# Expert loop of a routed feed-forward layer: first product's bias folded into the weights, PE order changed, output copies shared between two engines

### What is the reference?

```python
def _L1_ffn_ref(x, Wr, br, W1, b1, g1, be1, W2, b2):   # 16 experts, top 2
    x_flat = x.reshape(-1, x.shape[-1])
    probs = softmax(x_flat @ Wr + br)
    topk_w, topk_idx = top_k(probs, 2)
    topk_w = topk_w / sum(topk_w)
    h = einsum('nc,ech->neh', x_flat, W1) + b1
    h = gelu(layernorm(h, g1, be1))                     # exact gelu
    expert_out = einsum('neh,eho->neo', h, W2) + b2
    return sum(take(expert_out, topk_idx) * topk_w)
...
x = x + 0.5 * _L0_ffn_ref(_layernorm(x), ...)
x = x + _L0_attn_ref(_layernorm(x), ...)
x = x + 0.5 * _L0_ffn_ref(_layernorm(x), ...)
x = x + 0.5 * _L1_ffn_ref(_layernorm(x), ...)           # m3
x = x + _L1_attn_ref(_layernorm(x), ...)
x = x + 0.5 * _L1_ffn_ref(_layernorm(x), ...)           # m5
```

### Which lines change?

- The bias b1 is no longer added by a product. POOL forms b1 less row 0 of w1 for each expert during attention, DVE adds that to all 128 rows of w1 before the experts are centred, and DVE adds 1 to the first column of the normalised rows of each half (a row's sum is zero before that, so that the product is x w1 + b1). The product L1191 goes, and so does the splitting of b1 into three bf16 parts.
- The PE order of a step is: turn u, w1 product of u+3, turn of rows u+4, w2 product of u-1 (before: turn u, turn of rows u+4, w1 product of u+3, w2 product of u). At the boundary between the halves one w2 product and the w1 product of group 7 come ahead of the wait for the second half's rows.
- Of the 16 output copies, those of groups 1, 3, 5, 7, 9, 11 and 12 to 15 are made by DVE. The store of group u is issued behind gelu u+2 (before: gelu u+1).
- DVE's pairs of groups are 0 | 1,2 | 3,4 | 5,6 | 7 | 8 | 9,10 | 11,12 | 13,14 | 15 (before: 0 | 1,2 | ... | 13,14 | 15).
- The bias rows (now b2 alone) are gathered behind all 16 sends and loaded behind the fourth load of rows; the second half's turned table and scales are made one step sooner, the scales in another PSUM bank; the gelu table is loaded ahead of the loop.

```diff
+        BY_VECTOR = [g % 2 == 1 or g >= 2 * NGR - 4 for g in range(2 * NGR)]
+        def moe_pool_b1(pool):
+            pool.wait_ge(s_b1w, 32)
+            for i in range(8):
+                pool.wait_ge(a.mpu, turn_at[NO - 2] + 3 * i)
+                two = slice(2 * i, 2 * i + 2)
+                ins = nc.gpsimd.tensor_tensor(r_b1[:, two], r_b1[:, two], r_w10[:, two], ALU.subtract)
+            ins.then_inc(s_b1, 1)
...
@@ moe_vector_slots
             nc.vector.tensor_tensor(r_u, ps[:, bank, 0:P], r_run[:, 8:8 + P], ALU.add).then_inc(m.base, 1)
+            dve.wait_ge(m.n.xl_a, m.n.applied[b] + 1)
+            dve.wait_ge(m.n.xl_v, m.n.applied[b] + 1)
+            first = xl[:, TB * b:TB * (b + 1), 0]
+            yield vs.mark(nc.vector.tensor_scalar(first, first, 1.0, None, ALU.add))
...
@@ moe_pool_send
-                if k == 0:
-                    moe_pool_bias(pool, m)
+            moe_pool_bias(pool, m)
...
@@ hidden(u)
-                    pe.wait_ge(m.brow, 48 * m.turn)
...
-                pe.matmul(ps[:, bank, :], pick[:, g, :], brow[:, m.b, :, 0, :], start=True, stop=False)
                 for j in range(k):
                     ins = pe.matmul(ps[:, bank, j * P:(j + 1) * P], t_xt[:, u % 2, j * P:(j + 1) * P],
-                                    w1[...][:, bass.ds(at[j], P)], start=False, stop=(j == k - 1))
+                                    w1[...][:, bass.ds(at[j], P)], start=True, stop=True)
...
@@ turn(u)
                 pe.wait_ge(t.z, u + 1)
+                if u > u0:
+                    pe.wait_ge(t.ac, u if last - u > 3 else u - 1)
...
@@ out(u)
                 pe.wait_ge(t.ac, u + 1)
+                if g == 0:
+                    pe.wait_ge(m.brow, 48 * m.turn)
-                elif u >= u0 + 1 and u != last - 2:
-                    pe.wait_ge(t.yc, u)
+                if u > u0 and last - u != 3:
+                    wait_out_in(pe, u - 1 if last - u > 2 else u - 2)
...
@@ moe_tensor
             routed(pair[0])
             turn_in(u0)
+            moe_tensor_turn_bases(pe, pair[1])
             for u in range(u0, u0 + LEAD):
                 turn_in(u + 1)
                 hidden(u)
-                between(u - u0)
+                if u == u0 + 1:
+                    moe_tensor_scales(pe, pair[1])
             routed(pair[1])
-            for u in range(u0, last - LEAD):
+            for u in range(u0, last):
                 turn(u)
-                if u + LEAD + 1 < last:
+                if u == u0 + NGR - LEAD:
+                    out(u - 1)
+                    turn_in(u0 + NGR)
+                    turn_in(u0 + NGR + 1)
+                    hidden(u0 + NGR)
+                    continue
+                if u + LEAD < last:
+                    hidden(u + LEAD)
+                if u + LEAD + 1 < last and u + LEAD + 1 != u0 + NGR:
                     turn_in(u + LEAD + 1)
-                hidden(u + LEAD)
-                out(u)
-            turn(last - 3)
-            turn(last - 2)
-            out(last - 3)
-            turn(last - 1)
-            out(last - 2)
+                if u > u0:
+                    out(u - 1)
             out(last - 1)
...
@@ moe_scalar
-            for u in range(u0, last - LEAD):
+            for u in range(u0, last):
                 gelu(u)
-                if u > u0:
-                    store(u - 1)
+                if u > u0 + 1:
+                    store(u - 2)
...
+                if u + LEAD < last:
+                    squares(u + LEAD)
+                if u + LEAD + 1 < last and u + LEAD + 1 != u0 + NGR:
                     rows(u + LEAD + 1)
-                squares(u + LEAD)
-                out_in(u)
+                if u > u0 and not BY_VECTOR[u - 1 - u0]:
+                    out_in(u - 1)
...
@@ moe_vector_tiles
+            starts = [u0] + list(range(u0 + 1, last + 1, 2))
+            starts.insert(NGR // 2 + 1, u0 + NGR)
+            for start, behind_it in zip(starts, starts[1:] + [last + 1]):
+                groups = range(start, behind_it)
                 for v in groups:
                     summed(v)
+                    if v >= u0 + 5 and (v - u0) % 2:
+                        out_in(v - 4)
                 dve.wait_ge(t.sqr, groups[-1] + 1)
                 vs.finish(Chain(rstds(groups[0], groups[-1])))
                 for v in groups:
                     scaled(v)
+            for v in range(last - 3, last + 1):
+                out_in(v)
             behind()
...
@@ vector, last octet of attention
+            vs.step(nc.vector.tensor_tensor(w1[:, :, :], w1[:, :, :], r_b1, ALU.add))
...
@@ scalar
             moe_scalar_gate(act, m3[1])
-            moe_scalar(act, m3, lambda: moe_scalar_scales(act, m3[1]))
+            load_gelu(act)
+            moe_scalar(act, m3)
```

More of the change, by code:

```diff
@@ L82, in build @@
         b2p = sb("b2p", [NE, 3, P], BF16)
-        brow = sb("brow", [24, B, 4, 2, P], BF16)
+        brow = sb("brow", [24, B, 4, P], BF16)
         pick = sb("pick", [24, 8, P], BF16)
@@ L153, in build @@
         s_set = sem("constants_set")
-        s_b1 = sem("b1_parts_ready")
-        s_b1row = sem("b1_rows_loaded")
+        s_b2, s_b2row = sem("b2_parts_ready"), sem("b2_rows_loaded")
+        s_b1w, s_b1 = sem("b1_and_w1_rows_loaded"), sem("b1_less_w1_rows")
         s_clean = sem("rows_cleared")
@@ L927, in build @@
         r_end = arena_f(19520, 32, NE)
-        r_bias = arena_b(20032, 2, 3, P)
+        r_bias = arena_b(20032, 3, P)
+        r_b1, r_w10 = arena_f(16384, NE, P), arena_f(0, NE, P)
         r_tix = [route_f(1692 + b, 1).bitcast(I32) for b in range(B)]
@@ L931, in build @@
         r_tc = route_f(1710, 1)
+        r_gelu = route_f(1711, 1)
         t_xg = arena_f(0, B, NGR, 4, P)
@@ L972, in build, with wait_out_in @@
             z, zt, ac = sem("t_normed"), sem("t_normed_turned"), sem("t_gelu")
-            y, yc = sem("t_out"), sem("t_out_copied")
+            y, yc_a, yc_v = sem("t_out"), sem("t_out_copied_by_scalar"), sem("t_out_copied_by_vector")
             ys = [sem(f"t_out_stored{k}") for k in range(4)]
             yg = [sem(f"t_out_gathered{k}") for k in range(4)]
+        BY_VECTOR = [g % 2 == 1 or g >= 2 * NGR - 4 for g in range(2 * NGR)]
+        def wait_out_in(eng, u):
+            done = (BY_VECTOR * (u // (2 * NGR)) + BY_VECTOR)[:u + 1]
+            if BY_VECTOR[u % (2 * NGR)]:
+                eng.wait_ge(t.yc_v, done.count(True))
+            else:
+                eng.wait_ge(t.yc_a, done.count(False))
+        def moe_pool_b1(pool):
[5 more added lines that the diff above has]
+            ins.then_inc(s_b1, 1)
         def tiles_in(g):
@@ L1004, in moe_tensor_scales @@
         def moe_tensor_scales(pe, m):
-            bank = m.logit_bank
+            bank, at = m.scale_bank, m.scale_at
             pe.wait_ge(m.pick, m.i + 1)
@@ L1089, in moe_scalar_gate, with load_gelu @@
             nc.scalar.activation(d, d, ACT.Tanh, scale=0.5).then_inc(m.gap, 1)
+        def load_gelu(act):
+            nc.scalar.activation(r_gelu, cc("ones")[:, 0:1], ACT.Gelu)
         def moe_scalar_scales(act, m):
             act.wait_ge(m.gs, m.i + 1)
-            nc.scalar.activation(r_sel[m.b].rearrange("p a b -> p (a b)"), ps[:, m.logit_bank, 256:320], ACT.Copy)\
+            nc.scalar.activation(r_sel[m.b].rearrange("p a b -> p (a b)"), ps[:, m.scale_bank, m.scale_at:m.scale_at + 64], ACT.Copy)\
                 .then_inc(m.gsel, 1)
@@ L1158, in moe_sync, with moe_tensor @@
             for m in pair:
-                moe_sync_bias(sp, m)
                 for g in range(NGR):
                     moe_sync_load(sp, m, g)
-        def moe_tensor(pe, pair, between):
+                    if g == NGR // 2 - 1:
+                        moe_sync_bias(sp, m)
+        def moe_tensor(pe, pair):
             u0 = NGR * pair[0].i
@@ L1190, in hidden @@
                 bank = HIDDEN_BANKS[u % 4]
-                pe.matmul(ps[:, bank, :], pick[:, g, :], brow[:, m.b, :, 0, :], start=True, stop=False)
                 for j in range(k):
                     ins = pe.matmul(ps[:, bank, j * P:(j + 1) * P], t_xt[:, u % 2, j * P:(j + 1) * P],
-                                    w1[:, :, :].rearrange("c e f -> c (e f)")[:, bass.ds(at[j], P)], start=False, stop=(j == k - 1))
+                                    w1[:, :, :].rearrange("c e f -> c (e f)")[:, bass.ds(at[j], P)], start=True, stop=True)
                 ins.then_inc(t.h, 1)
@@ L1207, in out @@
                 pe.wait_ge(t.ac, u + 1)
+                if g == 0:
+                    pe.wait_ge(m.brow, 48 * m.turn)
                 bank = out_bank(last - u)
-                if u == last - 1:
-                    pe.wait_ge(t.yc, u - 1)
-                elif u >= u0 + 1 and u != last - 2:
-                    pe.wait_ge(t.yc, u)
+                if u > u0 and last - u != 3:
+                    wait_out_in(pe, u - 1 if last - u > 2 else u - 2)
                 regs, at = where.pop(u)
```

(103 more changed lines are left out.)

29 lines of the change are left out of this document (9 added, 20 removed).

### What did one profiled run look like?

The page is one execution under the profiler, slowest core; times in us unless marked ns, Lnnn a source line. Parts: engine busy times, 40 slices in busy tenths (PEclk is TensorE's granted clock), DMA queues, the critical chain, the costliest instruction groups (busy, mean ns, idle before and its releaser), DMA issues.

```text
span 628.0 us, 9473 instructions
## 1 busy us (share of the span) xinstructions
PE 511.1 (81%) x3030; PEld 272.3 (43%) x3033; DVE 484.0 (77%) x1373; ACT 327.2 (52%) x645; POOL 142.4 (23%) x188
## 2 busy tenths in 40 slices
PE   7586979989999999899485899886797686899800
PEld 3352322322222232244252677674555354777600
DVE  5998988897888998776987666788788858666822
ACT  2345446865667676698231678745233102678700
POOL 3000020000000000000075702654000072713645
PEclk9986959998999999999887899979698977799965
DMA  5006500028733100000134385421000015273432
GB/s 200 2 1 152 94 2 0 18 67 150 209 105 106 30 3 2 1 2 4 38 138 137 107 252 170 132 65 34 2 2 1 3 55 151 69 215 87 132 93 67
DMA packets 55981, 48.62 MB, mean 77 GB/s; under 512 B 5758, under 2 KB 48190, under 8 KB 55678
## 3 DMA queue, kind: packets, MB, share of 16 engines
q1 hardware_dynamic: 35326, 31.31, 18.3%
q0 software_dynamic: 4224, 8.59, 4.7%
q10 hardware_dynamic: 16384, 8.13, 4.5%
HBM read 24.94 MB, written 20.60 MB: 73 GB/s over the span
## 4 chain that ended last, share of the span: by engine, by line
PE 46%; DVE 26%; issue 10%; POOL 7%; DMA 5%; ACT 4%; SPq 2%; POOLq 0%; ACTq 0%; DVEq 0%
PE ps L747 7%; PE ps L716 7%; PE ps L737 7%; POOL rows_in L1105 5%; DVE arena L803 4%; PE ps L1193 4%; PE ps L1216 3%; POOL arena L1130 2%; PE ps L1174 2%; DVE stat L249 1%; PE ps L1201 1%; PE ps L1555 1%; PE ps L1499 1%; DMA row<-in_rows 1%; ACT arena L1687 1%
## 5 line engine op out<-in xcount | busy, mean ns | idle before, releaser
L803 DVE TENSOR_REDUCE arena<-ps 128x1 f32<-128x512 f32 x256 | 162.4, 683 | 26.9 <-PE ps L716 26.5
L869 ACT ACTIVATE arena<-ps 128x512 f32<-128x512 f32 x256 | 138.3, 602 | 61.0 <-PE ps L737 59.6
L716 PE MATMUL ps<-arena 96*128 96x512 bf16 x256 | 99.0, 399 | 7.9 <-DVE arena L803 6.8
L737 PE MATMUL ps<-arena 99*128 99x512 bf16 x256 | 96.9, 390 | 3.3 <-DMA arena<-arena 2.7
L1105 POOL DMA_INDIRECT rows_in<-xl,route x64 | 62.5, 977 | 149.4 <-DVE route L1061 131.1
L1130 POOL DMA_INDIRECT arena<-rows_out,route x64 | 61.5, 961 | 78.5 <-DMA rows_out<-arena 51.8
L747 PE MATMUL ps<-arena 128*32 128x512 f32 x512 | 69.7, 617 | 0.6 <-ACT arena L869 0.4
L737 PEld LDWEIGHTS ps<-arena 99*128 99x128 bf16 x256 | 25.0, 99 | 75.3 <-ACT arena L869 47.1
L716 PEld LDWEIGHTS ps<-arena 96*128 96x128 bf16 x256 | 25.2, 99 | 51.4 <-DVE arena L803 33.7
L1280 ACT ACTIVATE arena<-ps,route 128x128 f32<-128x128 f32 x124 | 46.5, 461 | 1.3 <-PE ps L1201 1.2
L1327 DVE TENSOR_REDUCE arena<-arena 128x4 f32<-128x512 f32 (+1 forms) x32 | 21.1, 663 | 30.7 <-ACT arena L1270 30.7
(11 more groups left out here) (283 smaller groups left out, 853.5 us busy)
## 6 DMA issues: line engine op xcount, KB each, us to landing
arena<-rows_in SPq DMA_DIRECT2D x28, 256.0 KB, 5.1
rows_out<-arena ACTq DMA_DIRECT2D x28, 256.0 KB, 2.6
rows_in<-zerob SPq DMA_DIRECT2D x2, 1920.0 KB, 11.1
arena<-att_parts SPq DMA_DIRECT2D x12, 256.0 KB, 8.5
arena<-in_consts SPq DMA_DIRECT2D x2, 1024.0 KB, 6.1
arena<-zerob SPq DMA_DIRECT2D x1, 2048.0 KB, 12.4
arena<-att_parts SPq DMA_DIRECT2D x14, 128.0 KB, 8.1
att_parts<-arena SPq DMA_DIRECT2D x6, 256.0 KB
```

What stands on the lines that cost most here:

```text
L716: pe.matmul(ps[:, bank, :], a_qs[0:96, b, h, j * P:(j + 1) * P], a_ks[0:96, b, h, keys * 512:(keys + 1) * 512], start=True, stop=True).the ...
L737: pe.matmul(ps[:, score_bank(n), :], a_ks[0:99, b, h0 + h4, i * P:(i + 1) * P], a_qs[0:99, b, h0 + h4, half * 512:(half + 1) * 512], start ...
L803: nc.vector.tensor_reduce(a_nm[:, k % 2, o % 2, k // 2:k // 2 + 1], ps[:, bank, :], AX.X, ALU.max, negate=True).then_inc(a.mpu, 1)
L869: nc.scalar.activation(a_p[:, n % 16, :], ps[:, score_bank(n), :], ACT.Exp, scale=0.25).then_inc(a.ex, 1)
```

### How fast was the old version?

| what | before |
|---|---|
| time, median of 3 runs | 626.15 us |
| profiled execution: time, span | 630.14 us, 628.0 us |
| PE, DVE, ACT, POOL busy | 81%, 77%, 52%, 23% of the span |
| PE granted clock, mean | 0.896 |
| loop of m3: first turn of rows to last copy | about 342 to 406 us |
| loop of m5: first turn of rows to last copy | 527.6 to 597.7 us |
| w1 product L1193, w2 product L1216: PE busy | 39.1 us, 37.7 us |
| ACT copy of a group out of PSUM, L1289 | 585 ns, 32 of them |
| DVE sum of squares L1327 | 663 ns, 32 of them |
| POOL send L1105, fetch L1130 | 977 ns, 961 ns, 64 of each |
| last store of m5 issued, last data added to x | 597.7 us, 625.7 us |

### Did it help?

New time over old: 1.0077, so slower.

The changed kernel took 634.43 us (median of 24 runs, 629.03 to 638.64) against 629.65 us for the kernel before in its 24 runs: ratio 1.0077, 95% interval 1.0054 to 1.0101. The forecast was 620.6 us (616.0 to 626.0), 0.991 of the 626.15 us that it started from. So the change made the kernel slower, by 0.8%, where 0.9% less was forecast.

A forecast was written before the change was run, and what follows sets the result against it. TensorE was taken to set the pace of the expert loop, busy for all of 12.70 us. From 626.15 us, 4.5 (m5) and 1 (m3) came off, the front counting 0: 620.6 us, with 616.0 to 626.0 us 8 times in 10.

The forecast's parts named there:

- The step of the prediction that failed: Expert loop: VectorE's new copies fit its idle time but nearly fill it; two near m5's end cost about 1 us.
- The small waits in the steady part: m5's loop: 3.37 us a group leaves the pair of root chains hardly any slack, costing about 0.5 us.
- The terms given for m5: m5: 3.5 us bias products, 1.4 us delayed w2 product, 1 us earlier start saved; 1 us copies, 0.5 us waits lost.
- m3: 1 us saved was forecast: m3: linear block waits for first half's fetch; group 7's later store takes back most of the gain, 1 us saved.
- m5: 4.5 us saved was forecast: m5, whose end sets the kernel's end: 4.5 us saved, and the last fetch can move up by it.
- The loop's earlier start: Start of m5's loop: earlier scales and the missing bias wait start it perhaps 1 us sooner.
- The front: Ahead of m3's loop: gather saves 1.3 us, column step costs 1 us, w1 addition under 1 us mostly covered; together 0.
- Bias product: Expert loop on TensorE: removal saves 0.32 us a group, 3.5 us over some 11 products by m5's last pair.
- The other side: Copies and root chains make VectorE pace-setter, 0.4 us over 26 groups; group 7's store delays fetches: 631 us; over 1% slower 0.10.

### Why was the prediction wrong?

**The main cause.** The slowdown comes from the six output copies within the loop (groups 1, 3, ..., 11) that were given to VectorE, together with the new order at the boundary between the halves, which makes two single root chains (the reciprocal roots of group 7 and of group 8) out of a pair. With only these six on VectorE the kernel took 634.55 us (ratio 1.0074 to the kernel before), with only the last four of the ten 623.69 us (0.9903), with none 622.95 us (0.9891); the changed kernel with all ten took 634.43 us (1.0077). Some 11 us hang on six copies per loop of 0.6 us each. But they cost that only beside the new boundary: with the boundary of before put back and all ten copies left on VectorE the kernel took 627.86 us (0.9992), and with the copies put back too 626.17 us (0.9971), a difference within the noise (the loops of the two profiles differ by 2.1 and 3.0 us). Not their length but their place in two queues costs the time.

**How they cost it: the wait of TensorE.** A VectorE copy is queued behind the scaling and the summing of later groups, and up to the last groups there is one PSUM bank for the w2 product, so that TensorE can't start the next one. (Below, "turn u" is the second turn of group u, on TensorE.) Chain of waits of the changed kernel, boundary of m3; start us, us, what:

```profile
364.77 0.18 DVE arena L235
...
364.97 1.29 DVE arena L1385 x2
366.25 0.46 DVE arena L1358
366.71 0.61 DVE arena L1365
...
367.46 0.58 PE ps L1239
368.04 2.01 PE ps L1241 x8
370.05 0.85 PE ps L1199 x4
...
370.92 0.60 ACT arena L1293
```

The end of a root chain (L235), two scalings, a sum, and only then the copy (L1365) for which the w2 product (L1239, L1241) has waited; behind that product stand the turn of the second half's rows (L1199) and their copy by ScalarE (L1293). With all copies on ScalarE the same place reads, PE's timeline (start us, us, engine, line, operation, operands, idle before):

```profile
365.02 0.66 PE L1226 MATMUL ps<-cst,arena 128*128 128x128 f32 x4 [0.67 <-DVE arena L1387]
365.60 0.38 PE L1239 MATMUL ps<-brow,pick 24*128 24x512 bf16 x1
365.92 1.16 PE L1241 MATMUL ps<-w,arena 128*128 x8
366.91 1.04 PE L1199 MATMUL ps<-cst,arena 128*128 128x128 f32 x8
```

The product follows the turn at once. The step from turn 5 to 6 took 4.30 us there, 6.92 us in the changed kernel. There were three such waits in each loop, 2.8 us in m3 and 3.4 us in m5: at this place, behind it, and in the tail. With the boundary of before only the one in the tail was left, 1.1 us.

**How they cost it: the store in ScalarE's queue.** ScalarE issues the store of a group that VectorE has copied, in front of its own squares. Chain of the changed kernel a few steps on in m3:

```profile
377.38 0.67 DVE arena L1358
378.05 0.61 DVE arena L1365
...
378.68 0.37 ACTq L1178
...
379.15 0.61 ACT arena L1300
...
379.78 0.70 DVE arena L1358
```

The squares (L1300) wait behind the store (L1178), the store for the copy, and VectorE's next sum (L1358) for the squares. ScalarE's waits in m3's loop name it, 1.1 us once; in m5 it was 1.66 us before the squares at 572.28 us. The Trainium skill says the same of the queues: its page "TensorE: Matmul & The Clock Gate", section "Architectural detail: the array is 16× 32×32, not 1× 128×128", has ScalarE and VectorE as strict first-in-first-out. The trace agrees: ready squares stand still for 1.1 to 1.7 us behind a store that they don't need.

**The clock makes the idle stretches dearer.** Windows of the changed kernel, m3's boundary and m5's tail:

```profile
core 0: us, PE busy (x) PEld busy (x) DVE busy (x) ACT busy (x) POOL busy (x), PEclk, DMA share, GB/s
365.00:367.40 2.40, 0.66 (x4) 0.42 (x4) 2.39 (x5) 0.99 (x3) 0.00 (x0) 0.98 1.14 339
367.40:370.90 3.50, 3.44 (x15) 3.03 (x16) 2.52 (x13) 1.11 (x3) 0.00 (x0) 0.52 1.10 287
...
590.00:592.80 2.80, 0.68 (x5) 0.43 (x5) 2.73 (x7) 1.03 (x3) 2.19 (x3) 0.96 0.30 78
592.80:599.30 6.50, 6.48 (x25) 5.03 (x25) 3.64 (x16) 1.98 (x6) 4.79 (x6) 0.50 0.48 131
```

In front of each drop TensorE stood idle twice, once for VectorE's scaling (0.82 us in m3, 1.06 in m5) and once, 1.09 us, for its copy. Behind a stretch in which TensorE was busy for 0.68 of 2.80 us the granted clock was 0.50, the lower of its two levels (1.2 of 2.4 GHz), for 6.5 us, and a w2 product took 2.0 instead of 1.09 us. In the kernel with copies on ScalarE the window 367.4 to 370.9 us had a clock of 1.00, and so had the tail of m5. What the clock costs by itself shows at the boundary: with only the six odd copies on VectorE and the clock at 1.00 the step from turn 5 to 6 of m3 took 5.45 us, with the clock at 0.52 in the changed kernel 6.92 us. The kernel with all copies on ScalarE, from turn 2 to turn 15 of m5:

```profile
544.74:586.75 42.01, 38.88 (x291) 32.28 (x289) 31.34 (x122) 35.79 (x86) 14.86 (x17) 1.00 0.54 151
```

TensorE was busy for 38.88 and idle for 3.1 us of it, in the changed kernel busy for 42.13 and idle for 6.5 us of 48.61 at a mean clock of 0.94. So half of the 6.6 us between these loops is idle time, and half the same work done more slowly. Counted from turn 0 the difference is 5.0 us (56.73 against 51.69): the kernel with the copies on ScalarE met the low clock too, but earlier, and took 5.18 us from turn 1 to 2 at a mean clock of 0.67, where the changed kernel took 3.62 us. In the other kernels with this order the same step took 3.6 or 5.1 us too, whoever made the copies, so it can't be laid on them. "TensorE: Matmul & The Clock Gate" of the Trainium skill, section "What's actually happening", calls the throttled state the default and activity what releases it; these windows agree so far, since the clock was low behind little work and full again behind the busy 6.5 us.

**The step of the prediction that failed.** It said that the copies "fit into its idle time, but nearly fill it", and priced them with one copy in the last root chain and one ahead of a product at about 1 us. The measure with and without them is 11 us (634.43 against 622.95). Beside the boundary of before 1 us would have been of the right size (1.7 us between the medians); that the new boundary puts a root chain more ahead of the copies was given no term at all. Busy time was the wrong scale: from turn 2 to turn 15 of m5 the changed kernel's VectorE is busy 36.57 of 48.61 us and so still idle for 12 us, but a queue served in order delivers a copy only after the root chain in front of it, and three copies per loop were needed sooner. The small waits in the steady part, priced at 0.5 us, were right in kind: turns 9 to 11 took 6.88 us for two steps, against 6.74 by the counted 3.37 us a group. (The terms given for m5 add up to 4.4 and not 4.5 us, which changes nothing.)

**m3: 1 us saved was forecast, 1.4 us were lost.** That the linear block hangs on the first half's fetch, and that the store of group 7 had been moved back, was right: in the changed kernel TensorE waited 3.1 and 1.4 us for the fetched rows before the linear block's turns of rows. In the kernel before it was nearly a tie with the loop's end (0.3 us of wait for the rows). From turn 2 to the first fetch of m3 took 25.4 us before, 28.0 us with the new order and all copies on ScalarE, and 33.7 us in the changed kernel: 2.6 us for the later w2 product and store, and 5.7 us more for the copies. With only the six odd copies on VectorE and the clock at 1.00 it took 31.1 us, so that part of the 5.7 us is the clock. The last of the linear block's turns of rows for the first half began at 411.88 instead of 410.50 us, in one profiled execution of each.

**m5: 4.5 us saved was forecast.** Without the six copies on VectorE it was about right. From the count of the second half's routing to the last fetch of m5 it took 75.7 us before, 72.8 us with all copies on ScalarE and 70.8 us with only the last four on VectorE, so 2.8 and 4.9 us less; in the changed kernel it took 76.5 us. The whole kernel with all copies on ScalarE took 0.9891 of before, where the forecast was 0.991; that these two agree so well is in part luck, since the front was mis-sized (below). The loop's earlier start, put at 1 us, measured 0.5 us (10.8 instead of 11.3 us from that count to turn 0).

**The front was mis-sized.** For what stands ahead of m3's loop the forecast had a gather of 1.3 us saved, 1 us lost to the column of ones and under 1 us to the addition to w1, together 0. Turn 0 of m3 came at 347.26 us instead of 352.27 us, 5 us sooner (345.3 to 350.2 us in the other kernels that have the new front). Of that, 1.8 us stand in the first turn of rows already (339.58 instead of 341.41 us), behind sends that no longer hold the bias gather. From there to turn 0 it took 10.9 us before, at a mean granted clock of 0.84, 9.1 us in the kernel with the loop of before and only the bias product gone (0.98), and 7.7 us in the changed kernel (0.97). So the new order at the loop's start brought about 1.4 us, and the missing product and the clock, which was not separated from it, 1.8 us. In the changed kernel the loop had spent all of it before the first half's fetch.

**Bias product.** The forecast gave 0.32 us a group to its removal. Removed alone, in the old loop, it gave 0.9972 (0.9931 to 1.0013) and no shorter loop (m3's turns 2 to 15 45.64 against 44.60 us), since TensorE then waited 4.6 us for gelu instead of 1.5 us. Only with the w2 product put off by one step does the loop use it: 42.25 us with all copies on ScalarE and the boundary of before. The kernel as a whole did not get faster by it, though (0.9971 against 0.9972). In m3 the profiles show why: the store of group 7 came later in the new order, and the first fetch began 27.6 us behind turn 2, against 26.5 us in the old.

**The other side.** The strongest way to a slower kernel named the right mechanism, VectorE's copies and root chains and group 7's late store, with 631 us. Slower by over 1% was given 1 chance in 10. It was wrong in spreading the loss as 0.4 us over 26 groups; it sits at the boundary and in the tail. That its number is near the measured one is therefore in part luck.

**What stays open.** The linear block, which was not edited, took 119.2 us from the turn of its last first-half rows (411.88 us) to m5's second count (531.08 us), against 116.8 us before, and between 115.0 and 119.2 us in the profiles of the other kernels; so its 2.4 us can't be charged to the change. With the copies shared, the exchange at the boundary costs 0.8% (1.0077 with it, 0.9992 without it); with all copies on ScalarE it seems to help (0.9891 with it, 0.9971 without it, and 0.9903 with only the last four on VectorE), but single profiles show the reverse order (spans 622.0 and 620.3 us, the second from the fastest of its ten runs), the intervals overlap, the kernel with exchange and no copies on VectorE has four runs only, and no run isolates why. One part can be seen: without the exchange TensorE waited 0.6 us in m3 and 1.2 us in m5 for the second half's rows, with it not at all. That the time goes to the place of a copy in the queue and not to something else that it does was read from the chains, and fits that the same copies cost little once a root chain less stands ahead of them; a kernel that moves the copies alone within VectorE's order was not tried.

### What carries over to other kernels?

Before work moves to an engine with idle time, ask not how much idle time it has but what stands in front of the moved instruction in its queue and who needs the result by when: here six 0.6 us copies a loop, with root chains of 2.6 us in front of them, cost 11 us, while four like them behind the last chain cost nothing. Price two changes to one queue together: the copies beside the old boundary cost at most a little, and the new boundary without the copies cost nothing. Look also at what waits for the moved result in the old engine's queue, such as a store in front of that engine's next useful work. And when a product is removed from the busiest engine, check that the next wait in the step (here gelu) moves too, or nothing comes of it.

### What did the runs show of the hardware that was not expected?

- Two idle gaps of TensorE of 1.06 and 1.09 us, with 0.66 us of work between them, stood before 6.5 us at a granted clock of 0.50; one of 0.82 and one of 1.09 us stood before 3.5 us at 0.52 in m3. At the same boundary with one gap of 0.67 us ahead of turn 5 the clock stayed at 1.00, but so it did with gaps of 1.02 and 1.09 us in m3 of the kernel with the odd copies on VectorE, while the same two gaps in m5 of that kernel stood before 3.6 us at 0.55. So short gaps close together can cost the clock, and don't always.
- The same code in front of the loop brought turn 0 of m3 at 346.71, 348.93, 345.34 and 350.21 us in four kernels that differ only behind it, so differences of single profiles of 2 to 5 us at absolute times mean little here. Differences within a loop are firmer, but not free of it: the step from turn 1 to 2 of m5 took 3.62 us in one kernel and 5.18 us in another with the same code there, by the clock alone.
